# Four down chunks split into single-pass products, and a new order of the score stage, in a fused tokenizer and transformer layer

## What was changed

Order of the score stage: the power of pair 3 moves from before the stage into its step 3; tanh, arctan and the logarithms of images 2 and 3 move to steps 4 to 7; the logarithms of images 4 to 7 and the power of pair 0 move behind the stage, the last turned output between them. Key masses, v products, the moments and the GpSimd differences get new steps. The clip is one instruction per image instead of two. Outputs are turned back two images at a time, so there are four evacuations instead of eight. In the down product, chunks 0 to 3 of the hidden layer are split by GpSimd into a float32r high part and a rest, and multiplied as three single-pass products with w_down split the same way; chunks 4 and 5 stay float32. The turned outputs, the squares of q and k, and sigmoids and gates (now four buffers) share one place in SBUF, as do `outT` and the inverse norms. Left out here: the split of w_down in the tokenizer, semaphores, the job list, and the changed indices that follow from turning two images at a time and from four sigmoid buffers (each sigmoid from unit 4 on waits until the unit four back has been split).

```diff
@@ -37,6 +37,7 @@
 HK = HID // P
+SPLIT = 4
 G = 8
@@ -706,20 +716,21 @@
         qT, kT = sb("qT", CK, 2, TG), sb("kT", CK, TG)
-        sq = sb("sq", 4, HALF)
-        inv = sb("inv_norm", 2, HALF)
+        oT = sb("oT", CK, TG)
+        by_unit = oT[:].rearrange("p c n -> p (c n)").rearrange("p (u n) -> p u n", u=4)
+        sq, sig = by_unit, by_unit
+        outT = sb("outT", 2, HALF)
+        inv = outT
         vw_all = sb("v_weighted", G, VW)
         vw = vw_all[:, :, 0:NH * VD].rearrange("p s (h d) -> p s h d", d=VD)
-        outT = sb("outT", 2, NH * S // 4)
         sc = sb("scores", G, SC)
         osum = sb("o_sum", 2, NH)
-        o = sb("o", 2, C)
-        oT = sb("oT", CK, TG)
-        hid = sb("hidden", HK, TG)
-        sig = sb("sigmoid", 2, HALF)
-        act_gate = sig
+        o = sb("o", 4, C)
+        hid = sb("hidden", HK - SPLIT, TG)
+        hid_high, hid_lo = sb("hidden_high", SPLIT, TG, dt=F32R), sb("hidden_lo", SPLIT, TG, dt=F32R)
+        act_gate, hid_full = sig, sig
 
@@ -760,22 +772,24 @@
 
-        STEPS_AT = [[], [("logs", 0)], [("logs", 1)],
-                    [("logs", 2), ("set", SIG_ATAN), ("tanh", 0)],
-                    [("atan", 0), ("set", LN_EXP), ("logs", 3)],
-                    [("ln", 0), ("logs", 4)], [("exp", 0), ("logs", 5)], [("logs", 6)]]
+        STEPS_AT = [[], [("logs", 0)], [("logs", 1)], [],
+                    [("set", SIG_ATAN), ("tanh", 0)], [("atan", 0), ("set", LN_EXP)], [("logs", 2)], [("logs", 3)]]
+        LAST_STEPS = [("ln", 0), ("exp", 0)] + [("logs", n) for n in range(4, G)]
 
 
-        POWERS = [(1, "ln"), (1, "exp"), (2, "ln"), (3, "ln"), (2, "exp"), (3, "exp")]
-        MASS_AT = {0: 1, 1: 2, 3: 3}
+        POWERS = [(1, "ln"), (1, "exp"), (2, "ln"), (2, "exp")]
+        POWERS_AT = {3: 3}
+        MASS_AT = {0: 1, 2: 2, 4: 3}
+        DIFFERENCES_AT = {2: 0, 3: 1, 6: 2, 7: 3}
         RSTD2_AT = 2
         LAST_AT = 3
-        V_AT = {4: 0, 5: 1, 6: 2, 7: 3}
+        TURNED_AT = {3: 0, 5: 1, 7: 2, G + 1: 3}
+        V_AT = {5: (0,), 6: (1,), 7: (2, 3)}
         DOWN_AT = {-1: (0,), 0: (1,), 1: (2,), 2: (3,), 3: (4,), 4: (5,)}
@@ -894,6 +911,16 @@
 
+            def hidden_parts(g, u):
+
+                j, hf = u % HK, u // HK
+                at = slice(hf * HALF, (hf + 1) * HALF)
+                pool.wait_ge(full_ready, g * UNITS + u + 1)
+                pool.tensor_copy(hid_high[:, j, at], hid_full[:, u % 4, :]).then_inc(high_ready, 1)
+                pool.wait_ge(high_ready, low_count(g, u))
+                pool.tensor_tensor(hid_lo[:, j, at], hid_full[:, u % 4, :], hid_high[:, j, at], ALU.subtract
+                                   ).then_inc(low_ready, 1)
+
             def add_bias(it):
@@ -906,15 +933,21 @@
                         add_bias(it)
-                    if 1 in now and s:
-                        difference(it + 1, s - 1)
+                    if 2 in now and s == 5:
+                        pool.wait_ge(x1_ready, (it + 3) * NR)
+                    if 1 in now and s in DIFFERENCES_AT:
+                        difference(it + 1, DIFFERENCES_AT[s])
                 if 1 in now:
-                    difference(it + 1, G - 1)
+                    for s in range(4, G):
+                        difference(it + 1, s)
                 for u in range(4 if 2 in now else 0):
 
-                if 1 in now:
-                    scale_values(it + 1, 0)
+                for u in range(UNITS):
+                    if 0 in now and u % HK < SPLIT:
+                        hidden_parts(it, u)
+                    if 1 in now and u == 7:
+                        scale_values(it + 1, 0)
 
@@ -1007,30 +1042,41 @@
 
+            def steps(it, wanted):
+                for step, n in wanted:
+                    if step == "logs":
+                        logs(it + 1, n)
+                    elif step == "set":
+                        act.preload_act_table_set(n)
+                    elif step in ("tanh", "atan"):
+                        angle(it + 1, n, step)
+                    else:
+                        power(it + 1, n, step)
+
             def body(it, before, now):
                 for s in range(G):
+                    if 0 in now and s - 1 in TURNED_AT:
+                        out_turned(it, TURNED_AT[s - 1])
                     if 0 in now and s not in OUT_ON_DVE:
                         weighted_out(it, s)
-                    if s == 2 and 2 in now:
+                    if s == 4 and 2 in now:
                         rstd(rstd1, mv1, mv1_ready, it + 2, rstd1_ready, rstd_order(it, 1))
-                    for step, n in STEPS_AT[s] if 1 in now else ():
-                        if step == "logs":
-                            logs(it + 1, n)
-                        elif step == "set":
-                            act.preload_act_table_set(n)
-                        elif step in ("tanh", "atan"):
-                            angle(it + 1, n, step)
-                        else:
-                            power(it + 1, n, step)
-                    if 0 in now and s > 1:
-                        out_turned(it, s - 2)
+                    if 0 in now and s in POWERS_AT:
+                        power(it, POWERS_AT[s], "ln")
+                        power(it, POWERS_AT[s], "exp")
+                    if 1 in now:
+                        steps(it, STEPS_AT[s])
+                if 0 in now:
+                    out_turned(it, 2)
                 if 1 in now:
-                    logs(it + 1, G - 1)
+                    steps(it, LAST_STEPS[0:1])
                 if 0 in now:
-                    out_turned(it, G - 2)
-                    out_turned(it, G - 1)
+                    out_turned(it, 3)
+                if 1 in now:
+                    steps(it, LAST_STEPS[1:])
+                if 0 in now:
                     if 2 not in now:
@@ -1110,11 +1156,11 @@
 
-            def clip(g, s, q):
-                dve.wait_ge(s_done, g * 2 * G + 2 * s + q + 1)
-                dve.tensor_scalar(sc[0:S, s, 4 * PAIR * q:4 * PAIR * (q + 1)].rearrange("p (b n) -> p b n", b=2),
-                                  ps[0:S, 2 * q:2 * q + 2, 0:2 * PAIR], -1.0 + COS_EPS, 1.0 - COS_EPS,
-                                  ALU.max, ALU.min).then_inc(clip_ready, 1)
+            def clip(g, s):
+                dve.wait_ge(s_done, g * 2 * G + 2 * s + 2)
+                dve.tensor_scalar(sc[0:S, s, :].rearrange("p (b n) -> p b n", b=4),
+                                  ps[0:S, 0:4, 0:2 * PAIR], -1.0 + COS_EPS, 1.0 - COS_EPS,
+                                  ALU.max, ALU.min).then_inc(clip_ready, 2)
 
@@ -1128,12 +1174,12 @@
                 dve.wait_ge(sig_ready, g * UNITS + u + 1)
-                dve.tensor_tensor(act_gate[:, u % 2, :], bank(4 + NUMBER["gu", ("gate", u)] % 4, HALF),
-                                  sig[:, u % 2, :], ALU.mult).then_inc(gate_ready, 1)
+                dve.tensor_tensor(act_gate[:, u % 4, :], bank(4 + NUMBER["gu", ("gate", u)] % 4, HALF),
+                                  sig[:, u % 4, :], ALU.mult).then_inc(gate_ready, 1)
                 dve.wait_ge(gate_ready, g * UNITS + u + 1)
-                dve.tensor_tensor(hid[:, j, hf * HALF:(hf + 1) * HALF],
-                                  bank(4 + NUMBER["gu", ("up", u)] % 4, HALF), act_gate[:, u % 2, :], ALU.mult
-                                  ).then_inc(hid_ready, 1)
+                dst = hid_full[:, u % 4, :] if j < SPLIT else hid[:, j - SPLIT, hf * HALF:(hf + 1) * HALF]
+                dve.tensor_tensor(dst, bank(4 + NUMBER["gu", ("up", u)] % 4, HALF), act_gate[:, u % 4, :], ALU.mult
+                                  ).then_inc(full_ready, 1)
 
@@ -1197,20 +1243,20 @@
                     if score:
-                        clip(it + 1, s, 0)
+                        clip(it + 1, s)
                     if out_ and s:
                         head_out(it, s - 1)
-                    if score:
-                        clip(it + 1, s, 1)
+                    for t in DOWN_AT.get(s, ()) if down else ():
+                        result(it - 1, t)
                     if out_ and s in MASS_AT:
                         key_mass(it, MASS_AT[s])
-                    for t in DOWN_AT.get(s, ()) if down else ():
-                        result(it - 1, t)
-                    if score and s in V_AT:
-                        values(it + 1, V_AT[s])
-                    if proj and out_ and s == 1:
+                    for k in V_AT.get(s, ()) if score else ():
+                        values(it + 1, k)
+                    if proj and out_ and s == 3:
                         moments1(it + 2)
-                    if proj and s == 6:
+                    if proj and s == 5:
+                        if out_:
+                            dve.wait_ge(hb_ready, it + 1)
                         normalise(x1, h_in, mv1, rstd1, mv1_ready, rstd1_ready, it + 2, x1_ready)
@@ -1341,12 +1387,17 @@
                 if t == 0:
```

(84 more changed lines are left out.)

## What the kernel has to compute

```python
h = concatenate([tokenizer(x), txt], axis=1)                  # 64 x 82 x 256
h = h + attention(layernorm(h))
h = h + ffn(layernorm(h))

def attention(x):                                             # 16 heads of 16
    q, k, v = split(x @ w_qkv.T + b_qkv)
    cos = l2norm(q) @ l2norm(k).T                             # 82 x 82 per head and image
    score = (1.0 + arccos(clip(cos, -1 + 1e-7, 1 - 1e-7))) ** -3.2
    n_r, n_c = score.sum(-1), score.sum(-2)
    kt = score / n_r[..., :, None] / n_c[..., None, :]
    probs = kt / kt.sum(-1, keepdims=True)
    return (probs @ v) @ w_out.T + b_out

def ffn(x):                                                   # hidden size 768
    return (silu(x @ w_gate.T / 127) * (x @ w_up.T / 127)) @ w_down.T / 127
```

## Baseline

| | |
|---|---|
| median of 3 runs | 1025.32 us (1024.32 to 1031.98) |
| profiled execution, own time | 1024.9 us, span 1022.5 us |
| PE busy | 814.7 us (80%) |
| PEld busy | 657.5 us (64%) |
| ACT busy | 668.4 us (65%) |
| DVE busy | 648.0 us (63%) |
| POOL busy | 349.9 us (34%) |
| chain that ended last | ACT 31%, PE 27%, DVE 17% |
| granted TensorE clock, 250 to 1020 us | 0.94 |

### One profiled run, no edit

One profiled execution on the slowest core, in us unless ns is written; L12 is line 12 of the kernel. 1 busy time (PEld: TensorE's weight loads), 2 busy tenths in 40 slices (PEclk: granted clock), 3 DMA queues, 4 the chain that ended last, 5 costly groups with the idle time before them and its releaser, 6 DMA issues.

```text
span 1022.5 us, 17258 instructions
## 1 busy us (share of the span) xinstructions
PE 814.7 (80%) x6962; PEld 657.5 (64%) x6962; DVE 648.0 (63%) x1464; ACT 668.4 (65%) x753; POOL 349.9 (34%) x256
## 2 busy tenths in 40 slices
PE   4979552666378988898899888888988898787797
PEld 3844221555266966786678677766966786586696
DVE  0565643463576687678767777776687677665552
ACT  0212120499996799689778977896799688767210
POOL 3032331256165037205620642265037204700100
PEclk9989765777579999999999999999999998998989
DMA  9730001101001000200100010001000000100000
GB/s 298 280 107 0 1 10 34 62 1 31 1 2 36 28 1 28 63 1 4 56 32 1 28 32 32 2 28 38 26 2 27 32 1 2 46 13 1 28 1 26
DMA packets 23309, 36.84 MB, mean 36 GB/s; under 512 B 1424, under 2 KB 20496, under 8 KB 23104
## 3 DMA queue, kind: packets, MB, share of 16 engines
q1 hardware_dynamic: 21344, 29.40, 8.5%
q0 software_dynamic: 1888, 6.36, 2.0%
HBM read 30.05 MB, written 10.75 MB: 40 GB/s over the span
## 4 chain that ended last, share of the span: by engine, by line
ACT 31%; PE 27%; DVE 17%; issue 4%; POOL 2%; DVEq 1%; DMA 0%; SPq 0%; ACTq 0%
PE ps L1335 11%; ACT scores L990 7%; ACT scores L993 5%; PE ps L1299 5%; DVE key_mass L1149 5%; ACT scores L944 4%; ACT ln_one_plus_cos L943 4%; ACT scores L974 3%; PE ps L1348 3%; PE ps L1390 2%; ACT scores L977 2%; POOL scores L887 2%; DVE stats L1063 2%; ACT L1022 2%; PE ps L1284 1%
## 5 line engine op out<-in xcount | busy, mean ns | idle before, releaser
L887 POOL TENSOR_TENSOR scores<-ln_one_plus_cos,scores 82x1312 f32<-82x1312 f32 x64 | 190.6, 2989 | 58.3 <-ACT scores L944 58.3
L1348 PE MATMUL ps<-w_down,hidden 128*128 128x256 f32 x576 | 148.4, 412 | 22.8 <-DVE h L1140 22.5
L880 POOL TENSOR_TENSOR v_weighted<-v_weighted 82x256 f32<-82x256 f32 x64 | 39.1, 611 | 330.8 <-DVE v_weighted L1152 330.8
L1348 PEld LDWEIGHTS ps<-w_down,hidden 128*128 128x128 f32 x576 | 114.8, 206 | 44.8 <-DVE h L1140 25.0
L1115 DVE TENSOR_SCALAR scores<-ps 82x656 f32<-82x656 f32 x128 | 104.8, 828 | 28.1 <-PE ps L1270 28.1
L1149 DVE TENSOR_REDUCE key_mass<-scores 82x16 f32<-82x1312 f32 x64 | 95.3, 1489 | 21.4 <-ACT scores L993 21.4
L1335 PE MATMUL ps<-x2T,w_gate_up 128*128 128x328 f32 x384 | 93.3, 324 | 7.2 <-DVE sigmoid L1131 4.0
L1335 PE MATMUL ps<-x2T_lo,w_gate_up 128*128 128x328 f32 x384 | 90.7, 318 | 5.8 <-DVE x2T_lo L1093 5.8
L1335 PE MATMUL ps<-x2T,w_gate_up_lo 128*128 128x328 f32 x384 | 90.3, 316 | 0.0
L984 ACT ACTIVATE sigmoid<-ps 128x328 f32<-128x328 f32 x96 | 42.1, 439 | 72.3 <-PE ps L1335 72.0
L1131 DVE TENSOR_TENSOR sigmoid<-ps,sigmoid 128x328 f32<-128x328 f32 x96 | 47.1, 491 | 65.8 <-ACT sigmoid L984 65.8
(11 more groups left out here) (189 smaller groups left out, 1689.0 us busy)
## 6 DMA issues: line engine op xcount, KB each, us to landing
h_in<-tokens SPq DMA_DIRECT2D x8, 640.0 KB, 4.4
h_bias<-tokens SPq DMA_DIRECT2D x8, 640.0 KB, 4.4
out<-h SPq DMA_DIRECT2D x8, 640.0 KB, 3.3
tokens<-in_txt SPq DMA_DIRECT2D x1, 4928.0 KB, 36.7
patches<-in_patches SPq DMA_DIRECT2D x1, 2304.0 KB, 23.7
patches<-in_patches SPq DMA_DIRECT2D x1, 1536.0 KB, 17.0
h_in<-tokens SPq DMA_DIRECT2D x8, 128.0 KB, 4.3
h_bias<-tokens SPq DMA_DIRECT2D x8, 128.0 KB, 4.3
```

The costliest lines, as they stand in the source:

```text
L887: pool.tensor_tensor(sc[0:S, s, :], lnp[0:S, s % 2, :], sc[0:S, s, :], ALU.subtract).then_inc(x_ready, 1)
L1348: last = pe.matmul(bank(b, C), hid[:, k, ROWS[t]:ROWS[t] + P], w.d[:, k, :], start=(k == 0), stop=(k == HK - 1))
```

## Measured

The kernel now needs 1.8% more time.

| | before | after |
|---|---|---|
| median | 1024.82 us (1021.01 to 1031.98, 4 runs) | 1044.61 us (1042.58 to 1045.21, 4 runs) |
| ratio | 1 | 1.0181, 95% interval 1.0124 to 1.0239 |
| profiled execution | span 1022.5 us | span 1042.4 us |
| PE busy | 814.7 us | 814.0 us |
| ACT busy | 668.4 us | 672.1 us |

The kernel became slower by 20 us. Lines of the page after: busy time of TensorE, the engines' shares of the chain that ended last, and the two GpSimd groups that answer to the earlier trace rows.

What follows compares the result with a forecast made beforehand. ScalarE was taken to bound the score stage and TensorE the gate/up stage. About 3.5 us in each of seven iterations, 25 us, plus 3 us for the last down product made 28 us: 997 us, range 978 to 1018.

Steps and rivals of the forecast that it cites:

- gain of 3.5 us per iteration: Score stage to first q/k product: about 3.5 us left in each of seven iterations, 25 us in all.
- ScalarE's hole of 6.8 us: From 599.7 to 606.5 us, behind the score stage: ScalarE has 0.04 us of work, which moved work can fill.
- 12 us of work: One exponential and four pairs of logarithms, 1.2 to 1.3 us an instruction, put behind the last turned output.
- 1.4 us for waits for GpSimd's differences: Last logarithm pairs: GpSimd's difference takes 3.0 us against 2.4 us of a pair, so they wait some 1.4 us.
- 2 us for TensorE: Before the projection: despite down tiles saving 2.4 us per group, TensorE was still expected 2 us late.
- the last turned output some 10 us earlier: End of the score stage: that output moves ahead of the logarithms, so TensorE must reach the projection some 10 us earlier.
- The split down product: Down tiles: 2.4 us instead of 2.8 us each, 2.4 us less per group.
- 3 us forecast for the last group: Last group's down product, which nothing covers: the split gains 3 us there.
- GpSimd's share: Gate/up stage: copy and subtraction for 8 of 12 units, 0.73 us each, under the 2 us of a unit.
- The strongest way to no gain: Score stage: third power, 4.7 us, holds TensorE's banks; TensorE pays back the hole and 1 us more per iteration; 1032 us.

## Review

### Why the prediction was wrong

The forecast was 997 us (978 to 1018), with a chance of 0.07 for slower by over 1%; measured were 1044.6 us.

**The main cause.** The new order puts an exponential and four pairs of logarithms (one pair per image) on ScalarE between the last turned output and the first evacuation of the q/k products. ScalarE works in order, so the first evacuation comes 13.6 us behind the last turned output (7.2 us before), while the last turned output comes only 5.4 us earlier than before. TensorE fills its banks, stands for 4.5 us, and then runs the q/k stage at a granted clock of 0.66, which makes it 13.0 us long instead of 10.8. Per full iteration that is 6.4 + 2.1 - 5.4 = 3.1 us lost. The six full iterations lose 23.0 us (one of them 3.2 us more than the others), the way to the first of them 2.7 us, and the last two iterations give back 5.8 us: 20 us. Shown by runs: with two of the four pairs put behind the q/k evacuations, and nothing else changed, the kernel took 1008.0 us (ratio to before 0.982), and with one pair put ahead of the last turned output 1014.3 us (0.988).

**The step that failed** is the gain of 3.5 us per iteration. The prediction filled ScalarE's hole of 6.8 us with 12 us of work, took off 1.4 us for waits for GpSimd's differences and 2 us for TensorE, and so counted on the last turned output some 10 us earlier. That the hole could be filled was right, and so were the 1.4 us (0.82 + 0.48 us). But work of 12 us and its waits don't fit into 7 us; what is over has to be paid by an earlier last turned output, and the 2 us for TensorE had no row behind them. The last turned output came 5.4 us earlier, 4.6 us short of the 10. The slower q/k stage, 2.1 us, had no term at all. Together they turn 3.5 us gained into 3.1 us lost.

**What came to limit the score stage.** The prediction looked at TensorE and ScalarE alone. VectorE was never summed up, though it had the moments, the key masses, the clips and the normalisation in that stage, all in order. In the changed kernel the chain of waits runs along it through the middle of the stage, and ScalarE is idle for 7.7 of 45.9 us. Delaying VectorE by 2.4 us in that stage (by dropping the waits that keep it and GpSimd apart) moved the last turned output by 3.7 us; taking ScalarE's wait of 2.4 us for the moments away, by computing them two steps earlier, moved it by nothing. So that VectorE's chain is what kept the 10 us down to 5.4 is likely and not shown, and neither is that the score stage can't be made shorter than 46 us in this order.

**The clock had no term at all.** The prediction counted how busy TensorE would be, and not what its standing still costs behind it. The trace of the kernel before already had a case, a down tile of 4.54 us instead of 2.79 us behind 2.6 us of idle time, in a stretch at a clock of 0.67:

```profile
...
564.75 4.54 PE L1348 MATMUL ps<-w_down,hidden 128*128 128x256 f32 x12 [2.61 <-DVE h L1140]
...
```

In the run with one pair of logarithms ahead of the last turned output, iterations of the same kernel at a clock of 1.00 and 0.74 differ by 2.6 us in the q/k stage. The Trainium skill, "TensorE: Matmul & The Clock Gate", section "What's actually happening", says that the half rate is the default and that activity releases it; the trace agrees, with 4.54 us of idle time, then a granted clock of 0.50, or 1.2 GHz, from 621.3 to 629.0 us, and 1.00 again in the gate/up stage behind it.

**The split down product** was rightly seen as small: a tile went from 2.79 to about 2.5 us (2.4 forecast). In the score stage, which TensorE doesn't limit, it's worth little. In the last two iterations it is worth more, 4.7 us in the new order and 6.6 us in the old one (3 us forecast for the last group). Alone, in the old order, it still made no difference that can be measured (ratio 0.9998, 0.9967 to 1.0029); in the profiled execution the first full iteration, in which VectorE and GpSimd collided, took 8.0 us more. The new order without the split took 1046.5 us, so the split isn't the cause of the loss either. GpSimd's share was forecast at 1.5 us per unit and measured at 0.46 + 0.89 us; it held nothing up in the gate/up stage, 26.5 us before and after.

**The strongest way to no gain**, at 1032 us, was that the third power, now between two evacuations of ScalarE, would hold TensorE up by the whole hole and more. It was put in the wrong place: TensorE reached the second half of the projection 5.2 us earlier than before, and the block behind the last turned output is what paid the gain back. How much of the 4.6 us by which the last turned output fell short is the third power's, no run shows.

### What to carry to other kernels

Work that is moved into an idle hole of an in-order engine is worth the hole's length and not its own: whatever is over stands in front of the next thing that another engine waits for, so compare the two lengths, and count on the work before it to come earlier only with a row for every engine in that stretch. Put the surplus behind the first instructions that free the other engine's buffers. When an experiment moves a wait and not the time, the wait was slack. And when a run shows no difference, look at single iterations: a gain in one and a collision in another can cancel.

### What the runs showed of the hardware

VectorE's normalisation, SBUF to SBUF in float32, takes 0.40 us an instruction and 2.03 us for six. Beside GpSimd's additions the six took 5.75 us, and the longest single one of that kernel 3.15 us, about as long as GpSimd's instructions (2.98 and 3.45 us), which didn't become slower. The loss looks like standing still until the other is done, not like sharing. The Trainium skill, "SBUF — State Buffer", section "Who interferes with whom", states that a `tensor_scalar` in a two-port mode and a GpSimd instruction exclude each other, the second one waiting for the first; the run agrees in its durations, and the mode of the instruction stands in no row. The kernel with the split alone met the same in one iteration, 7.33 us for the six. A wait of 1.3 us which keeps the two apart is the cheaper of the two by 2.4 us.

The half clock came back in every full iteration of the changed kernel, behind the same idle time of 4.5 us, and in none of the six iterations with two pairs behind the q/k evacuations, where that idle time is gone. The last idle time alone doesn't decide it: with one pair ahead of the last turned output, TensorE stood for 1.6 and 1.4 us at the same places in all six iterations, and the q/k stage was at a clock of 1.00 in three of them and at 0.74 to 0.86 in the other three.

What a half clock costs depends on where it falls. These are windows of the changed kernel, from two neighbouring iterations whose score stages have the same mean clock of 0.93:

```profile
...
592.00:598.00 6.00, 6.00 (x64) 5.04 (x64) 4.65 (x13) 4.38 (x5) 3.85 (x2) 0.50 0.00 1
...
```

```profile
...
697.00:701.00 4.00, 2.95 (x25) 2.47 (x26) 3.81 (x7) 1.41 (x2) 4.00 (x2) 0.56 0.00 0
701.00:705.70 4.70, 4.70 (x30) 4.70 (x29) 1.91 (x7) 2.72 (x2) 1.55 (x1) 0.65 0.01 3
...
```

In the first the half clock stands 31 to 37 us behind the table load, and the stage takes 45.9 us, no more than the 45.8 and 46.1 us at a clock of 1.00 with two pairs behind the q/k evacuations. In the second it stands at 37 to 46 us, where the last v products (0.42 us each instead of 0.28) are on the way to the last turned output, and the stage takes 48.8 us. That is the iteration of 102.2 us. The two iterations of 95.3 us with two pairs behind the q/k evacuations have their half clock in the same late place (0.53 and 0.61 from 389 to 397 us in one, 0.73 and 0.50 from 483 to 491 us in the other).
